# One block for eight phases in place of eight blocks with barriers, and fewer fill matmuls

## The diff under test

All eight phases are put in one block, and of the barriers only the one between setup and phase 0 is left (`JOINED` lists every pair of neighbours). In their place come semaphore waits at the heads of the phases: for the split weights of this phase (`arriving.low_done`), and for the last readers of buffers and PSUM banks that the new phase writes (`leaving.wait`). Semaphores of a phase are freed by GpSimd one phase later (`retire`). In the memory gate, TensorE reads the first block's rows and context where they lie, not from a copy made by GpSimd. Fill matmuls are taken out in three places: five each at the ends of gated attention (phases 0 and 6) and of self attention, and eight in every step of cross attention's loop. The four at the head of cross attention go to another bank. The waits of the phases not shown are of the same kind.

```diff
@@ -83,6 +83,9 @@
+JOINED = ((0, 1), (1, 2), (2, 3), (3, 4), (4, 5), (5, 6), (6, 7))
+
+
 class Ring:
...
@@ -215,11 +220,27 @@
-    def end_phase(self):
-
-        self.nc.clear_and_free_semaphores(self.phase_sems)
-        self.nc.all_engine_barrier()
+    def end_phase(self, joined=False):
+
+        self.kept_sems.append(self.phase_sems)
         self.phase_sems, self.front_sems = self.front_sems, []
+        self.joined = joined
+        if not joined:
+            self.group.close()
+            self.old_sems, self.kept_sems = sum(self.kept_sems, []), []
+
+    def retire(self):
+
+        if len(self.kept_sems) > 1:
+            self.nc.clear_and_free_semaphores(self.kept_sems.pop(0))
+
+    def block(self):
+
+        if not self.joined:
+            if self.old_sems:
+                self.nc.clear_and_free_semaphores(self.old_sems)
+            self.opened = self.group.enter_context(self.nc.Block())
+        return nullcontext(self.opened)
@@ -450,6 +471,18 @@
+class Leaving:
+
+    def __init__(self, **done):
+        self.done = done
+
+    def wait(self, eng, *names):
+
+        for name in names:
+            sem, count = self.done[name]
+            eng.wait_ge(sem, count)
+
+
 class Front:
...
@@ -795,6 +829,8 @@
             def head():
+                if n:
+                    sp.wait_ge(arriving.low_done, NB)
                 following.load(sp, 0)
...
@@ -976,8 +1013,12 @@
             def head():
+                if n:
+                    pe.wait_ge(arriving.low_done, NB)
                 project_keys(0, 0)
                 project_keys(0, 1)
+                if n:
+                    leaving.wait(pe, "expert_sums")
                 keep_clock(pe, core, 7, 3)
@@ -1018,7 +1059,6 @@
                 finish_block(NB - 1)
-                keep_clock(pe, core, 1, 5)
@@ -1152,7 +1192,13 @@
-    core.front = front
+    core.front, core.arriving = front, following
+    core.leaving = Leaving(
+        rows_out=(ring_o.full_of("wo"), ring_o.filled("wo", NB - 1)),
+        row_sums=(ring_o.empty_of("wo"), NB + 1),
+        value_banks=(ring1.empty_of("v11"), ring1.drained("v11", NB - 1)),
+        value_bank_1=(ring1.empty_of("v10"), ring1.drained("v10", NB - 1)),
+        value_bank_0=(ring1.empty_of("v01"), ring1.drained("v01", NB - 1)))
...
@@ -1206,10 +1254,12 @@
         def _(pool):
+            core.retire()
             pool.memset(core.spare[:, 2:3], 0.0).then_inc(started, 1)
...
                 norm.invert(pool, 1)
+                leaving.wait(pool, "rows_out")
                 following.split(pool, 0, started)
...
@@ -1244,6 +1296,8 @@
             def head():
+                pe.wait_ge(arriving.low_done, NB)
+                leaving.wait(pe, "value_bank_0", "value_bank_1", "value_banks")
                 up(0)
...
@@ -1329,31 +1387,32 @@
-    with nc.Block() as block:
+    with core.block() as block:
         @block.sync
         def _(sp):
+            sp.wait_ge(arriving.low_done, NB)
             sweep(sp, lambda: following.load(sp, 0), lambda u: following.load(sp, u), lambda: None)
...
         def _(pool):
+            core.retire()
+            leaving.wait(pool, "rows_out")
             pool.memset(prob[:, :, :, :], 0.0).then_inc(zeroed, 1)
-            def bring_rows(t):
-                if not first(t):
+            def bring_rows(t, reused=True):
+                if reused:
                     pool.wait_ge(ring1.full_of("xt"), ring1.filled("xt", t - 1))
...
-            def bring_context(t):
-                if not first(t):
+            def bring_context(t, reused=True):
+                if reused:
                     pool.wait_ge(ring1.full_of("mp"), ring1.filled("mp", t - 1))
...
             def head():
-                bring_rows(0)
-                bring_context(0)
-                bring_rows(1)
-                bring_context(1)
+                bring_rows(1, False)
+                bring_context(1, False)
                 following.split(pool, 0, zeroed)
@@ -1371,12 +1430,14 @@
             def turn_rows(t):
-                pe.wait_ge(rows_ready, t + 1)
+                if not first(t):
+                    pe.wait_ge(rows_ready, t)
                 pe_wait_free(pe, ring1, "xt", t)
+                block = core.x if first(t) else rows
                 for c in range(DC):
...
                         done = pe.transpose(psum[:, ring1.bank("xt"), (c * BT + k) * P:(c * BT + k + 1) * P],
-                                            rows[:, k, c * P:(c + 1) * P], core.col("ident"))
+                                            block[:, k, c * P:(c + 1) * P], core.col("ident"))
                 done.then_inc(ring1.full_of("xt"), 1)
@@ -1387,10 +1448,12 @@
             def memory(t):
-                pe.wait_ge(copied, 2 * t + 2)
+                if not first(t):
+                    pe.wait_ge(copied, 2 * t)
                 pe_wait_free(pe, ring1, "mp", t)
+                parts = (core.ctx_h, core.ctx_l) if first(t) else (ch_b, cl_b)
                 for k in range(BT):
-                    done = three(pe, psum[:, ring1.bank("mp"), k * D:(k + 1) * D], [b[:, tile(k)] for b in (ch_b, cl_b)], wm, True, True)
+                    done = three(pe, psum[:, ring1.bank("mp"), k * D:(k + 1) * D], [b[:, tile(k)] for b in parts], wm, True, True)
                 done.then_inc(ring1.full_of("mp"), 1)
@@ -1449,12 +1512,13 @@
             def head():
-                pe.wait_ge(zeroed, 1)
+                pe.wait_ge(arriving.low_done, NB)
                 turn_rows(0)
...
                 turn_rows(1)
+                pe.wait_ge(zeroed, 1)
...
@@ -1805,8 +1876,10 @@
             def head():
+                pe.wait_ge(arriving.low_done, NB)
                 for k in range(BT):
                     project_qk(0, k)
+                leaving.wait(pe, "context_sums")
                 sum_types()
@@ -1848,7 +1921,6 @@
                     project_out(NB - 1, k)
-                keep_clock(pe, core, 3, 5)
...
@@ -2180,12 +2260,14 @@
             def head():
+                pe.wait_ge(arriving.low_done, NB)
                 project_keys(0)
-                keep_clock(pe, core, 7, 4)
+                keep_clock(pe, core, 0, 4)
                 project_queries(0)
...
                 project_values(0, 0)
+                leaving.wait(pe, "row_sums_0", "row_sums")
                 keep_clock(pe, core, 7, 6)
@@ -2194,15 +2276,12 @@
                 pe.wait_ge(soft.less_done, BT * u - BT + 1)
-                keep_clock(pe, core, 0, 4)
                 project_queries(u)
-                keep_clock(pe, core, 1, 2)
                 score(u, 0)
...
                 pe.wait_ge(ring_k.empty_of("k0"), ring_k.drained("k0", u))
-                keep_clock(pe, core, ring_x.bank("xt"), 2)
                 weigh(u - 1, 0)
...
@@ -2567,7 +2655,8 @@
             if n != phases[-1]:
-                core.end_phase()
+                core.end_phase((n, n + 1) in JOINED)
+        core.group.close()
...
 # ---- launch: the host packs the inputs; nothing here computes on their values ----
```

More of the change, by code:

```diff
@@ L17 @@
-from contextlib import ExitStack
+from contextlib import ExitStack, nullcontext
 import numpy as np
@@ L183, in __init__ @@
         self.spare = sb("spare", [P, 3])
-        self.phase_sems, self.front_sems = [], []
+        self.phase_sems, self.front_sems, self.kept_sems, self.old_sems = [], [], [], []
+        self.joined, self.opened, self.group = False, None, ExitStack()
+        self.arriving, self.leaving = None, None
         self.ahead, self.front = False, None
@@ L775, in gated_attention @@
     following = NextWeights(core, n + 1)
+    arriving, leaving = core.arriving, core.leaving
     front = Front(core, lambda: rows_of_feed_forward(core, n + 1, xn, y, xh, xl))
@@ L1227, in up @@
                     pe_wait_free(pe, ring, job, t)
+                    if first(t) and i == 1:
+                        leaving.wait(pe, "row_sums")
                     for s in range(2):
@@ L1298, in _ @@
             sweep(dve, head, step, lambda: residual(NB - 1))
+    core.arriving = following
+    core.leaving = Leaving(rows_out=(ring.full_of("w2"), ring.filled("w2", NB - 1)))
 def memory_gate(core, n):
@@ L1604, in _ @@
             tail()
-    core.front = front
+    core.front, core.arriving = front, following
+    core.leaving = Leaving(
+        rows_done=(fused_done, 3 * NB),
+        context_sums=(ring2.empty_of("cx"), ring2.drained("cx", NB - 1)))
 def add_experts(dve, core, ring, jobs, mixed, t):
@@ L1704, in head @@
             def head():
+                core.retire()
+                leaving.wait(pool, "rows_done")
                 pool.memset(vals[:, :, :, :, :], 0.0).then_inc(cleared, 1)
@@ L2010, in _ @@
             sweep(dve, head, step, tail)
-    core.front = front
+    core.front, core.arriving = front, following
+    core.leaving = Leaving(
+        rows_out=(ring2.full_of("d1"), ring2.filled("d1", NB - 1)),
+        row_sums_0=(ring2.empty_of("d0"), ring2.drained("d0", NB - 1)),
```

(4 more changed lines are left out.)

## What the kernel has to compute

```python
# x: (32, 64, 256)   ctx: (32, 64, 128)
# phases 0 and 6: gated attention to the context, 16 heads of 64
q, (k, v) = layernorm(x) @ Wq * 64**-0.5, split(ctx @ Wkv)
x = x + tanh(attn_gate) * (softmax(where(mask, q @ k.T, min)) @ v) @ Wo
# phases 1 and 7: feed forward, width 1024
x = x + tanh(ff_gate) * (gelu(layernorm(x) @ W1) @ W2)
# phase 2: memory gate
m = ctx @ W_mem.T
c = softmax(x @ m.T / 16) @ m
x = rmsnorm(x + sigmoid(concat(x, c) @ W_gate.T + b_gate) * c) * norm_w
# phase 3: causal self attention with rotary positions, 16 heads of 16;
# each token takes one of two weight sets, by its type
x = x + where(vm, sdpa(...) @ v_dense, sdpa(...) @ l_dense)
# phase 4: cross attention to the context, 16 heads of 8
x = x + sdpa(rms_norm(x) @ cq_w, ctx @ ckv_w) @ cdense_w
# phase 5: one of two experts for each token, width 688
x = x + where(vm, v_expert(rms_norm(x)), l_expert(rms_norm(x)))
```

## Where the time went without the edit

| | before |
|---|---|
| median of three runs | 1176.33 us (1173.69 to 1177.61) |
| the profiled execution, its own time | 1173.12 us |
| its span in the profile | 1171.3 us |
| TensorE busy (PE) | 1077.7 us, 92% |
| VectorE busy (DVE) | 726.3 us, 62% |
| ScalarE busy (ACT) | 544.3 us, 46% |
| GpSimd busy (POOL) | 421.0 us, 36% |
| granted TensorE clock, mean | 0.981 of full speed |

### One profiled run, no edit

How to read it: one execution, slowest core, us unless ns; L and a number is a source line. 1 busy time by engine, 2 the same in 40 slices (tenths; PEclk the granted TensorE clock), 3 DMA queues, 4 the chain that set the end, 5 groups by cost and what they waited for, 6 DMA issues and landing times. The chain is left out here.

```text
span 1171.3 us, 33041 instructions
## 1 busy us (share of the span) xinstructions
PE 1077.7 (92%) x12735; PEld 952.6 (81%) x12735; DVE 726.3 (62%) x1434; ACT 544.3 (46%) x1073; POOL 421.0 (36%) x601
## 2 busy tenths in 40 slices
PE   4999999999989879999978885999979999999998
PEld 3899999799978757777645553999968999998998
DVE  4655544566638867888947773666526544555675
ACT  3665556432234335646446773333226556653221
POOL 3633433111125425243335775233135454331000
PEclk9999999999989989999989998999989999999999
DMA  7212311120000000000001113211112322221000
GB/s 242 48 45 58 76 45 45 37 88 6 6 28 27 18 4 3 3 2 3 1 19 47 55 56 102 71 51 46 33 46 70 84 58 58 54 49 33 27 18 27
DMA packets 56705, 52.40 MB, mean 45 GB/s; under 512 B 4552, under 2 KB 49168, under 8 KB 56528
## 3 DMA queue, kind: packets, MB, share of 16 engines
q1 hardware_dynamic: 54784, 47.21, 15.0%
q0 software_dynamic: 1632, 4.46, 1.2%
q10 hardware_dynamic: 240, 0.06, 0.0%
HBM read 26.28 MB, written 8.65 MB: 30 GB/s over the span
## 5 line engine op out<-in xcount | busy, mean ns | idle before, releaser
L526 POOL TENSOR_TENSOR p_e<-p_e,p_inverse 128x1024 f32<-128x1024 f32 x48 | 91.4, 1905 | 208.5 <-DVE p_inverse L522 208.5
L506 DVE TENSOR_REDUCE p_top<-psum 128x16 f32<-128x1024 f32 x64 | 78.2, 1222 | 139.1 <-PE psum L934 125.8
L465 PE MATMUL psum<-p_xh,w_h 128*128 128x256 f32 x512 | 146.0, 285 | 4.5 <-PEq L221 2.3
L466 PE MATMUL psum<-p_xl,w_h 128*128 128x256 f32 x512 | 144.9, 283 | 0.0
L467 PE MATMUL psum<-p_xh,w_l 128*128 128x256 f32 x512 | 144.9, 283 | 0.0
L583 ACT ACTIVATE p_pt<-psum 128x512 f32<-128x512 f32 x128 | 69.5, 594 | 77.3 <-PE psum L574 77.3
L465 PE MATMUL psum<-w_h,p_hid_h 128*128 128x256 f32 (+1 forms) x358 | 103.4, 289 | 0.3 <-DVE x L2523 0.3
L465 PEld LDWEIGHTS psum<-p_xh,w_h 128*128 128x128 f32 x512 | 97.6, 191 | 6.8 <-issue 3.5
L467 PE MATMUL psum<-w_h,p_hid_l 128*128 128x256 f32 (+1 forms) x358 | 100.8, 282 | 0.0
L466 PE MATMUL psum<-w_l,p_hid_h 128*128 128x256 f32 (+1 forms) x358 | 100.7, 281 | 0.0
L465 PE MATMUL psum<-w_h,p_oh 128*128 128x256 f32 (+1 forms) x304 | 95.5, 314 | 2.6 <-POOL p_ol L563 2.6
(11 more groups left out here) (267 smaller groups left out, 3051.8 us busy)
## 6 DMA issues: line engine op xcount, KB each, us to landing
p_vals<-p_staged SPq DMA_DIRECT2D x64, 256.0 KB, 4.5
w_raw<-in_w SPq DMA_DIRECT2D x24, 256.0 KB, 3.8
w_raw<-in_w SPq DMA_DIRECT2D x8, 536.0 KB, 3.9
w_raw<-in_w SPq DMA_DIRECT2D x8, 384.0 KB, 3.4
sorted_in<-x SPq DMA_DIRECT2D x17, 128.0 KB, 1.9
sorted_out<-x SPq DMA_DIRECT2D x17, 128.0 KB, 1.7
raw_w<-in_w SPq DMA_DIRECT2D x4, 512.0 KB, 7.0
out<-x SPq DMA_DIRECT2D x8, 256.0 KB, 2.1
```

The costliest lines, as they stand in the source:

```text
L465: pe.matmul(out, sh, mh, start=start, stop=False)
L466: pe.matmul(out, sh, ml, start=False, stop=False)
L506: dve.tensor_reduce(self.top[:, k, :], self.scores(k), AX.X, ALU.max).then_inc(self.top_done, 1)
L526: pool.tensor_tensor(self.e[:, k], self.e[:, k], wide(self.inverse[:, k, :], 2, SEQ), ALU.mult)\
```

## On the chip

The kernel now needs 1.5% less time.

The kernel takes 1157.96 us after the change (median of five runs, 1156.90 to 1160.50) against 1176.33 us before (1173.69 to 1178.73). The ratio is 0.9849, with a 95% interval of 0.9830 to 0.9868. The profiled execution took 1156.9 us, its span is 1155.1 us; before it was 1173.12 and 1171.3 us, at the low end of that kernel's runs. So the two profiles differ by 16.2 us where the medians differ by 18.4 us.

The account below looks back on a forecast made before the run. TensorE was taken to bound nearly every phase. Boundaries 12 us, end fills 3.5 us and loop fills 2 us sum to 17.5 us saved, giving 1159 us, range 1149 to 1170 us.

Parts of the forecast that it names:

- What TensorE waits for at the boundaries is what the change can give back: 12 us: At boundaries whose barriers go: TensorE's recoverable waits, with 2.8 us for the memory gate's copy, give 12 us.
- A wait that a barrier ends isn't all the barrier's: Only part returns at two boundaries: 1 of 6.5 us ahead of the experts, 2.5 of 4.9 us ahead of self attention.
- The discount at the boundary into self attention: Ahead of self attention: 2.5 of 4.9 us counted, as VectorE finishes the memory gate and is nearly full afterwards.
- The four other waits come back whole: At the four remaining boundaries whose barriers go: waits of 5.7 us should come back in full.
- Fifteen fills at ends of phases, 3.5 us: At ends of gated attention and self attention: five fills cost about 1.25 us; removing all fifteen gives 3.5 us.
- Eight fills in each step of the loop, 2 us: In cross attention's loop: removing the fills gains 0.26 us a step, 2 us over seven steps.
- The prediction's rival: In cross attention: half clock for most of the phase adds 35 us, 1194 us; chance of slower by over 0.3%: 0.04.

## Afterwards

### Why the time fell, and where the prediction's steps held

The main cause is the barriers. With only the barriers gone, and the first block of the memory gate read where it lies, all fills kept, the kernel took 1162.43 us against 1175.55 us before, 13.1 of the 18.4 us. No run parts the memory gate's reads from the barriers; the whole boundary into that phase gave 2.5 us in the trace of after, 1.5 us of it even with a barrier put back there. The fills at the ends of phases give the other 4.5 to 5 us, and only because the barriers are gone. Taking out the fills in cross attention's loop changed the kernel's time by nothing that the runs show.

The prediction was 1159 us and 1149 to 1170 us, and 1157.96 us was measured. Its steps:

**What TensorE waits for at the boundaries is what the change can give back: 12 us.** This held as the mechanism. By the landmarks in the traces the seven boundaries gave 13.7 us, fills included, against 15.5 us in the sum (12 us of waits and 3.5 us of fills). Closing the block anew at each boundary, with one barrier there, brought the kernel to 1169.0 us and the boundaries' gain down to 4.9 us. So 8.8 us of it is what one barrier at each boundary costs. At the last boundary the traces show how: with the barrier TensorE stands while VectorE makes its last addition to x, and without it the next phase's first matmul starts 0.2 us before that addition does.

**A wait that a barrier ends isn't all the barrier's.** The discount at the boundary into self attention was right to 0.2 us. It counted 2.5 of 4.9 us, and 2.7 us came back. But of the reasons given, VectorE's work at the end of the memory gate and its load in the phase behind, only the first was one. The first matmul there needs the low halves of its rows from VectorE, in the trace of after:

```profile
406.63 1.63 DVE L468 SCALAR_TENSOR_TENSOR p_xl_self<-psum,cols,p_xh_self 128x256 fp32r<-128x256 f32 x4
...
407.62 0.76 PE L498 MATMUL psum<-w_h,p_xh_self 128*128 128x512 f32 x1 [2.21 <-DVE p_xl_self L468]
```

TensorE waits 2.2 us for data there, and 4.9 - 2.2 = 2.7 us was the barrier. Ahead of the experts 1 us was counted of 6.5 us and 0.9 us came.

**The four other waits come back whole.** The prediction counted 5.7 us for four more boundaries, each wait in full. At the two from gated attention into feed forward, with their fills, 2.1 and 2.4 us came of 2.3 us counted, and at the one from self attention into cross attention 2.1 of 2.7 us. It failed at the one from the experts into gated attention: 2.0 us were counted, 0.8 us came. There TensorE does start sooner, 0.12 us behind its last matmul in place of 2.3 us, but the head then waits for the first rows to come back by DMA, through GpSimd's gather and VectorE's norm. In the trace of before:

```profile
854.42 1.06 POOL L834 DMA_INDIRECT x<-sorted_out,rank  x1 [0.67 <-DMA sorted_out<-x]
...
861.46 1.12 PE L382 MATMUL psum<-cols,p_xn 128*128 128x128 f32 x4 [3.89 <-DVE p_xn L343]
```

and after:

```profile
841.16 1.06 POOL L871 DMA_INDIRECT x<-sorted_out,rank  x1 [19.10 <-DMA sorted_out<-x]
...
848.25 1.11 PE L403 MATMUL psum<-cols,p_xn 128*128 128x128 f32 x4 [7.49 <-DVE p_xn L364]
```

TensorE's idle time grows from 3.89 to 7.49 us. The transposes start 10.08 us behind the experts' last matmul before (at 851.38 us) and 9.85 us behind it after (at 838.40 us): 0.2 us of the 2.0 came back. The other 0.6 us of the gain go with the clock. The 40 us behind the experts' last matmul, before:

```profile
851.38:891.38 40.00, 31.29 (x309) 25.93 (x308) 14.24 (x31) 17.00 (x28) 17.86 (x24) 0.87 0.25 64
```

and after:

```profile
838.40:878.40 40.00, 29.72 (x316) 24.97 (x315) 14.29 (x31) 17.17 (x28) 17.78 (x23) 0.91 0.24 63
```

The granted clock is 0.91 in place of 0.87. The three traces of kernels with two or three barriers at this place have 0.87, the five of kernels with one or none have 0.91, and this boundary gained 0.7 to 1.0 us in all five of them and nothing in the other three.

**Fifteen fills at ends of phases, 3.5 us.** As a term of its own this is wrong in a kernel with barriers: taken out of the kernel before they gave 1175.42 against 1176.11 us, which is nothing that can be measured, since TensorE then waited 3.0 us longer for the barriers. It becomes a true term once the barriers are gone. Put back into the kernel after they cost 5.1 us, of which the three boundaries behind them show 2.3 us; what the rest is stays open. The term stands in the sum with a fair size, and it belongs to the barriers' removal.

**Eight fills in each step of the loop, 2 us.** This is the step that missed. Its price for a step held: 0.26 us, read from the later end of fills and keys, was measured as 0.28 us where the clock was full, and from the middle of the head to the sixth step the trace of after is 1.7 us shorter than that of before (3.0 us in the steps, less 1.3 us in the head, where the granted clock fell from 1.00 to 0.87). But the kernel's time does not show it: with these fills put back the kernel took 1157.95 us, as without, and with the end fills in as well 1162.43 us against 1163.02 us. In the two traces with the fills put back the same stretch was 3.4 and 1.0 us longer than in their counterparts without, and other stretches, among them the boundary into the memory gate two phases ahead, were shorter. The runs with the loop's fills have a higher mean granted clock, 0.982 to 0.985 against 0.976 to 0.982, and 0.978 to 0.982 against 0.974 to 0.979. So the clock is a likely reason, but where it would pay for the fills is not shown, and the cause stays open.

The prediction's rival was that without the fills the clock would fall to half for most of cross attention and cost 35 us. TensorE's busy time in four steps of the loop does fall, from 48.5 to 42.8 us, but from the middle of the head to the sixth step the granted clock is 0.98 in the trace of after and 0.95 in the two others without these fills, against 0.97 or 0.98 in the five with them. A stretch at half clock within a step cost 0.9 us where it could be read. The rival's mechanism exists, and its price was far too high.

**What the sum left out.** At a boundary before there were two barriers, that of the closing block and an explicit one behind the clearing of semaphores. Clearing and second barrier took 0.8 us at the last boundary (1072.6 to 1073.4 us). Setup had them too, and there the prediction took 7.7 us of waiting as fixed; they became 7.1 us. The clearing now runs on GpSimd inside the next phase. A bare further barrier costs little: a third one in a row at each of eight ends made 1176.67 us of 1175.55 us.

The misses go in both directions. In the two profiles, 16.2 us apart, the boundaries gave 1.9 us less than counted, cross attention 1.7 us of 2 us, and setup with the first blocks of phase 0 gave 0.8 us that nobody had counted. The medians lie another 2.2 us further apart than the profiles. That the sum came within 1 us of the measured time is in part luck.

### What to carry to other kernels

Cost a barrier by what the first instruction behind it needs: the wait up to its last producer stays, only the rest comes back, and where a DMA closes the chain that is next to nothing. Work that pads an engine ahead of a barrier is free as long as it ends before the last engine arrives, and taking it out alone shows nothing; it becomes a cost on the day the barrier goes. Fills inside a loop may leave the kernel's time where it was though each step is shorter without them, so time the whole kernel in several runs with and without them, and look at the granted clock of every run, before counting them as waste. A window of a few undisturbed steps says little: four steps of this loop differed by 0.2 to 1.1 us, and a stretch of six steps with the end of the head by 1.0 to 3.4 us.

### What the runs showed of the hardware

- A barrier that all engines reach at once was passed in 0.4 us by the trace, and eight more of them cost 1.1 us (at most 2.9 us) in the whole kernel. Clearing a phase's semaphores between two barriers took GpSimd 0.5 us at the boundary looked at.
- The stretch after a boundary can run at half clock. Behind the barrier in the trace of before TensorE had been idle for 2.0 us, and from 853.69 us matmuls of 256 columns follow each other in 0.21 us (853.96, 854.17, 854.39 us), the granted clock from 854.4 to 857.4 us being 0.54 on the mean; with the barrier gone the same ones follow in 0.12 us (838.52, 838.64, 838.76 us), at a granted 1.00. These are the two levels, 1.2 and 2.4 GHz. The Trainium skill's page "TensorE: Matmul & The Clock Gate", section "Wait — 56ns, not 53.3ns?", puts the spacing at columns over 1.2 GHz when cold and columns over 2.4 GHz plus some 2.5 ns when warm, 213 and 109 ns for 256 columns as an estimate; the traces agree with the first, and are about 0.01 us above the second.
- Where half clock falls differs from run to run: between two landmarks around the boundary into the memory gate, the four kernels without barriers took 43.5 us (after), 43.4, 42.3 and, with the loop's fills back, which lie two phases later, 40.7 us, for the same work. The granted clock in these stretches was 0.92, 0.92, 0.96 and 1.00.
